# A cross-attention whose contexts are also laid out turned by the host, without turns on TensorE, and with GpSimd rounding the context rows

**Trace summary.** The page is one execution under the profiler, slowest core; times in us unless marked ns, Lnnn a source line. Parts: engine busy times, 40 slices in busy tenths (PEclk is TensorE's granted clock), DMA queues, the critical chain, the costliest instruction groups (busy, mean ns, idle before and its releaser), DMA issues. The chain is left out here.

```text
span 1754.9 us, 43816 instructions
## 1 busy us (share of the span) xinstructions
PE 1711.3 (98%) x14394; PEld 1492.7 (85%) x14394; DVE 1095.1 (62%) x2457; ACT 1055.0 (60%) x2675; POOL 764.1 (44%) x787
## 2 busy tenths in 40 slices
PE   7999999999999999999999999999999899998997
PEld 5888898888888898989898989888887688885886
DVE  5666666666666666666666666666665488884222
ACT  4667575666666666666665756566665476773221
POOL 3616252534344352526162626253433366664243
PEclk8999999999999999999999999999999999999999
DMA  4303131312212121213030303131220466664682
GB/s 148 92 13 97 31 81 34 72 49 57 58 48 64 42 73 33 76 30 83 22 90 16 96 24 85 36 74 37 68 56 8 123 185 197 194 190 137 216 324 71
DMA packets 110174, 150.56 MB, mean 86 GB/s; under 512 B 27912, under 2 KB 75788, under 8 KB 109648
## 3 DMA queue, kind: packets, MB, share of 16 engines
q1 hardware_dynamic: 103568, 135.97, 27.4%
q0 software_dynamic: 4480, 12.14, 1.8%
q10 hardware_dynamic: 1984, 0.92, 0.2%
HBM read 113.49 MB, written 37.04 MB: 86 GB/s over the span
## 5 line engine op out<-in xcount | busy, mean ns | idle before, releaser
L385 POOL TENSOR_TENSOR cs<-craw,cs 128x512 fp32r<-128x512 f32 x128 | 165.6, 1294 | 656.3 <-ACT cs L472 656.3
L677 PE MATMUL s_bank<-ct,qu 128*128 128x258 f32 x3072 | 432.4, 290 | 1.1 <-ACT prob L483 1.1
L677 PEld LDWEIGHTS s_bank<-ct,qu 128*128 128x128 f32 x3072 | 386.9, 190 | 24.9 <-issue 18.6
L483 ACT ACTIVATE prob<-s_bank,negmax 128x257 f32<-128x257 f32 x512 | 242.4, 476 | 242.5 <-DVE negmax L575 238.1
L677 PE MATMUL u_bank<-pt,cs 128*128 128x512 f32 x1536 | 379.4, 395 | 0.2 <-ACT pt L447 0.2
L677 PEld LDWEIGHTS u_bank<-pt,cs 128*128 128x128 f32 x1536 | 280.0, 188 | 58.9 <-ACT pt L447 0.5
L575 DVE TENSOR_REDUCE negmax<-s_bank 128x1 f32<-128x257 f32 x512 | 209.1, 419 | 192.4 <-PE s_bank L677 192.4
L390 POOL TENSOR_TENSOR prob<-prob,rinv 128x1024 f32<-128x1024 f32 x112 | 212.2, 1894 | 102.5 <-DVE rinv L579 100.9
L552 DVE TENSOR_TENSOR pt<-pt_bank,pt 128x512 fp32r<-128x512 f32 x256 | 172.9, 680 | 0.1
L571 DVE TENSOR_SCALAR u<-u_bank,c_last_group 128x512 f32<-128x512 f32 x128 | 96.1, 751 | 113.9 <-ACT u L466 113.8
L378 POOL TENSOR_TENSOR craw<-craw,clast 128x512 f32<-128x512 f32 x126 | 161.0, 1283 | 0.0
(11 more groups left out here) (177 smaller groups left out, 2689.4 us busy)
## 6 DMA issues: line engine op xcount, KB each, us to landing
craw<-in_ctx SPq DMA_DIRECT2D x128, 256.0 KB, 2.7
w_expert<-in_w_ffn SPq DMA_DIRECT2D x32, 768.0 KB, 6.6
clast<-in_ctx SPq DMA_DIRECT2D x128, 128.0 KB, 3.2
buf_d<-empty_rows SPq DMA_DIRECT2D x16, 642.5 KB, 6.0
rows<-buf_d SPq DMA_DIRECT2D x32, 257.0 KB, 3.5
v_d<-v_sb SPq DMA_DIRECT2D x16, 272.0 KB, 3.7
v_bd<-v_d SPq DMA_DIRECT2D x64, 68.0 KB, 2.3
x_next<-in_x SPq DMA_DIRECT2D x16, 256.0 KB, 2.7
```

The costliest lines, as they stand in the source:

```text
L385: pool.tensor_tensor(cs[:, s, 1, :, :], craw[:, b % CS, :, :], fp(cs[:, s, 0, :, :]), ALU.subtract).then_inc(c_split, 1)
L483: nc.scalar.activation(prob[:, b % 2, r, :], bank_of(("s", b, r))[:, 0:LK], ACT.Exp, bias=negmax[:, b % 2, r:r + 1], accum_out=rowsum[:, b ...
L677: mm = pe.matmul(out, w, m, start=first and i == 0, stop=last and i == len(terms) - 1)
```

**Old kernel.**

| what | before |
|---|---|
| time, median of 3 (lowest to highest) | 1755.62 us (1753.06 to 1756.14) |
| the profiled execution: its own time, its span | 1756.7 us, 1754.9 us |
| TensorE matmuls busy | 1711.3 us (98%) |
| TensorE weight loads busy | 1492.7 us (85%) |
| VectorE busy | 1095.1 us (62%) |
| ScalarE busy | 1055.0 us (60%) |
| GpSimd busy | 764.1 us (44%) |
| 16.00 to 1395.00 us (cross-attention): matmuls, weight loads, GpSimd busy | 1365.14, 1197.08, 573.57 us |
| the same stretch: granted clock, share of the DMA engines | 0.99, 0.21 |

**Reference program.**

```
x = x + cross(layernorm(x), ctx)            # x (128, 32, 256), ctx (128, 257, 256)
# cross(Q, C):
q = einsum("bsm,hmk->bhsk", Q, W_Q)
k = einsum("bsm,hmk->bhsk", C, W_K)
v = einsum("bsm,hmv->bhsv", C, W_V)
attn = softmax(einsum("bhqk,bhsk->bhqs", q, k) / 8)
heads = einsum("bhqs,bhsv->bhqv", attn, v)
return concat(heads) @ W_O
x = x + self_attention(layernorm(x))        # not touched
x = x + mixture_of_32_experts(x)            # not touched
```

**Modification.** The host lays each context out a second time, turned (`ctx_t`: features on partitions, 256 rows in the order of the kernel's chunks, then the last row twice), and also the last rows and W_K. The kernel loads the turned context of each batch into `traw` (2 buffers, 264 KB a load), and ScalarE and VectorE make the high and low parts of `ct` from there. The turns of contexts, of W_K and of the last rows on TensorE are gone, and the scores no longer have the last row subtracted; column 256 holds it instead of zero. ScalarE makes the high part of `ct` at the start of a batch instead of its end, and VectorE the low part after the second row maximum instead of after the reciprocal. The high part of `cs` is written by GpSimd, ahead of the remainder that it takes. The ring `m` has two contexts' places fewer, and the tail of the bookkeeping follows.

```diff
@@ -33,6 +33,9 @@
 GB = 8
 
 CS = 4
+
+CT = 2
+LT = LK + 1
 GT = GB * SQ
 G = NB // GB
 RT = H * SQ // P
...
@@ -97,7 +93,9 @@
         def _(sp):
             sp.dma_start(ident[:, :], ins["ident"]).then_inc(const_in, 16)
             sp.dma_start(wq_raw[:, 1, :], ins["wq"]).then_inc(wq_in, 16)
-            sp.dma_start(wk[:, :], ins["wk"]).then_inc(wk_in, 16)
+            sp.dma_start(wkt_raw[:, 1, :], ins["wk"]).then_inc(wk_in, 16)
+            for b in range(2):
+                sp.dma_start(traw[:, b, :, :], ins["ctx_t"][b]).then_inc(t_in[b], 16)
             for b in range(2):
                 sp.dma_start(clast[:, b, :], ctx_rows[b:b + 1, LM * D:LK * D].partition_broadcast(P)).then_inc(l_in[b], 16)
                 sp.dma_start(craw[:, b, :, :].rearrange("p c d -> p (c d)"),
...
@@ -116,24 +114,17 @@
             pool.wait_ge(half_set, 1)
             pool.wait_ge(moments, 1)
             pool.tensor_tensor(rstd[:, :, :], mean_var[:, :, 1:2], half[:, :, :], ALU.pow).then_inc(rstd_done, 1)
-            for b in range(2):
-                pool.wait_ge(l_in[b], 16)
-                pool.wait_ge(c_in[b], 16)
-                pool.tensor_tensor(craw[:, b], craw[:, b], clast[:, b, :].unsqueeze(1).broadcast_to([P, KC, D]), ALU.subtract)
 
         @block.scalar
         def _(act):
             nc.scalar.dma_start(x_in[:, :, :], x_rows[0]).then_inc(x_ld, 16)
-            nc.scalar.dma_start(cx[:, :], ins["ctx"][:, LM, :]).then_inc(cx_in, 16)
+            nc.scalar.dma_start(cxt[:, :, :], ins["c_last_t"]).then_inc(late_in, 16)
             act.wait_ge(wq_in, 16)
             nc.scalar.activation(wq[:, 0, :], wq_raw[:, 1, :], ACT.Copy, scale=DK ** -0.5).then_inc(wq_hi, 1)
             act.wait_ge(x_turned, 1)
             nc.scalar.activation(xnt[:, 0], x_ps[:, :], ACT.Copy).then_inc(xnt_hi, 1)
-            for n in range(NP // PP):
-                act.wait_ge(wk_turned, n + 1)
-                nc.scalar.activation(wkt[:, 0, n * PP:(n + 1) * PP, :].rearrange("p a d -> p (a d)"), wk_ps[n][:, :], ACT.Copy).then_inc(wk_hi, 1)
-            act.wait_ge(cx_turned, 1)
-            nc.scalar.activation(cxt[:, :, :].rearrange("p c b -> p (c b)"), c_ps[:, 0:KC * NB], ACT.Copy)
+            act.wait_ge(wk_in, 16)
+            nc.scalar.activation(wkt[:, 0, :, :].rearrange("p a d -> p (a d)"), wkt_raw[:, 1, :], ACT.Copy).then_inc(wk_hi, 1)
 
         @block.vector
         def _(dve):
...
@@ -339,11 +315,13 @@
                         if not (first and b < CS):
                             sp.wait_ge(c_split, g * GB + b - CS + 1)
                             sp.sem_inc(passed_sp, 1)
-                            sp.wait_ge(*filled(*turned_before(g, b)))
-                            sp.sem_inc(passed_sp, 1)
                         sp.dma_start(craw[:, b % CS, :, :].rearrange("p c d -> p (c d)"),
                                      ctx_rows[bass.ds(g * GB + b, 1), 0:LM * D].rearrange("b (p n) -> (b p) n", p=P)
                                      ).then_inc(c_in[b % CS], 16)
+                        sp.wait_ge(ct_lo, g * GB + b - CT + 1)
+                        sp.sem_inc(passed_sp, 1)
+                        sp.dma_start(traw[:, b % CT, :, :].rearrange("p c k -> p (c k)"),
+                                     ctx_t_rows[bass.ds(g * GB + b, 1)].rearrange("b p n -> (b p) n")).then_inc(t_in[b % CT], 16)
                     if b == 1:
 
                         if not first:
...
@@ -381,6 +359,9 @@
             def split_c(g, b):
 
                 s = b % 2
+                pool.wait_ge(*filled(*two_ago(g, b, "u")))
+                pool.sem_inc(passed, 1)
+                pool.tensor_copy(cs[:, s, 0, :, :], craw[:, b % CS, :, :]).then_inc(c_hi, 1)
                 pool.wait_ge(c_hi, g * GB + b + 1)
                 pool.tensor_tensor(cs[:, s, 1, :, :], craw[:, b % CS, :, :], fp(cs[:, s, 0, :, :]), ALU.subtract).then_inc(c_split, 1)
 
...
@@ -426,11 +407,10 @@
                     if b == LB - 2:
                         rstd_next(g)
 
-            pool.memset(fp(ct[:, :, :, :, LM:LM + 2]), 0.0).then_inc(pad_set, 1)
-
-            pool.sem_inc(c_less, 2)
-
-            pool.wait_ge(late_in, 16 * 2)
+            subtract(0, 0)
+            subtract(0, 1)
+
+            pool.wait_ge(late_in, 16 * 3)
             pool.tensor_copy(wo[:, 0, :], wo_raw[:, 1, :]).then_inc(wo_split, 1)
             pool.wait_ge(wo_split, 1)
             pool.tensor_tensor(wo[:, 1, :], wo_raw[:, 1, :], fp(wo[:, 0, :]), ALU.subtract).then_inc(wo_split, 1)
...
@@ -453,7 +433,9 @@
                 high(g, qu[:, 0, :, :, h, :], ("d", h), d_hi)
 
             def ct_high(g, b):
-                high(g, ct[:, b % 2, 0, :, 0:LM], ("ct", b), ct_hi)
+                act.wait_ge(t_in[b % CT], (g * (GB // CT) + b // CT + 1) * 16)
+                act.wait_ge(*filled(*scored_before(g, b)))
+                nc.scalar.activation(ct[:, b % 2, 0, :, :], traw[:, b % CT, :, :], ACT.Copy).then_inc(ct_hi, 1)
 
             def p_high(g, b):
                 for c in range(KC):
...
@@ -465,12 +447,6 @@
                 act.wait_ge(*filled(g, ("u", b, 0)))
                 nc.scalar.activation(u_rows(b, 0), bank_of(("u", b, 0))[:, :], ACT.Identity, bias=clg[:, 0, b:b + 1]).then_inc(u_act, 1)
 
-            def c_high(g, b):
-                s = b % 2
-                act.wait_ge(c_less, g * GB + b + 1)
-                act.wait_ge(*filled(*two_ago(g, b, "u")))
-                nc.scalar.activation(cs[:, s, 0, :, :], craw[:, b % CS, :, :], ACT.Copy).then_inc(c_hi, 1)
-
             def norm_next(g):
                 act.wait_ge(shift_done, g + 1)
                 for c in range(KC):
...
@@ -491,14 +467,13 @@
                     if b == LB + 1:
                         for c in range(KC):
                             high(g, xnt[:, 0, c, :], ("xt", c), xt_hi)
+                    if b + 1 < GB:
+                        ct_high(g, b + 1)
                     exps(g, b, 0)
                     exps(g, b, 1)
                     p_high(g, b - 1)
-                    c_high(g, b)
                     exps(g, b, 2)
                     exps(g, b, 3)
-                    if b + 1 < GB:
-                        ct_high(g, b + 1)
                     u_take(g, b - 1)
                     if b == LB - 1:
                         norm_next(g)
...
@@ -552,7 +526,8 @@
                 dve.tensor_tensor(out, held(what, out), fp(hi), ALU.subtract).then_inc(empties_of(what), 1)
 
             def ct_low(g, b):
-                low(ct[:, b % 2, 1, :, 0:LM], ct[:, b % 2, 0, :, 0:LM], ("ct", b), ct_hi, g * GB + b + 1)
+                dve.wait_ge(ct_hi, g * GB + b + 1)
+                dve.tensor_tensor(ct[:, b % 2, 1, :, :], traw[:, b % CT, :, :], fp(ct[:, b % 2, 0, :, :]), ALU.subtract).then_inc(ct_lo, 1)
 
             def q_low(g, p):
                 low(qt[:, p % QS, 1, :], qt[:, p % QS, 0, :], ("q", p), q_hi, g * NP + p + 1)
...
@@ -609,6 +584,8 @@
                             low(xnt[:, 1, c, :], xnt[:, 0, c, :], ("xt", c), xt_hi, g * KC + c + 1)
                     maxs(g, b, 0)
                     maxs(g, b, 1)
+                    if b + 1 < GB:
+                        ct_low(g, b + 1)
                     maxs(g, b, 2)
                     p_low(g, b - 1, 0)
                     maxs(g, b, 3)
...
@@ -616,8 +593,6 @@
                     invert(g, b)
                     if b == GB - 1:
                         scale(g, b)
-                    if b + 1 < GB:
-                        ct_low(g, b + 1)
                     if b == LB - 2:
                         stats_next(g)
                     u_take(g, b - 1)
...
@@ -676,16 +650,6 @@
                 for i, (w, m) in enumerate(terms):
                     mm = pe.matmul(out, w, m, start=first and i == 0, stop=last and i == len(terms) - 1)
                 return mm
-
-            def turn_c(g, b):
-                out = bank_of(("ct", b))
-                pe.wait_ge(c_less, g * GB + b + 1)
-                pe.wait_ge(*bank_free(g, ("ct", b)))
-                for d in range(KC):
-                    for c in range(KC):
-                        mm = pe.transpose(out[:, d * LM + c * P:d * LM + (c + 1) * P],
-                                          craw[:, b % CS, c, d * P:(d + 1) * P], ident[:, :])
-                mm.then_inc(fills["m"], 1)
 
             def project_q(g, p):
                 pe.wait_ge(*bank_free(g, ("q", p)))
...
@@ -708,7 +672,7 @@
 
             def scores(g, b, r):
                 if r == 0:
-                    pe.wait_ge(*emptied(g, ("ct", b)))
+                    pe.wait_ge(ct_lo, g * GB + b + 1)
                 if b == 0:
 
                     pe.wait_ge(*emptied(g, ("d", HR * r + 3)))
...
@@ -774,8 +738,6 @@
                     scores(g, b, 1)
                     turn_p(g, b - 1, 0)
                     turn_p(g, b - 1, 1)
-                    if b + 1 < GB:
-                        turn_c(g, b + 1)
                     scores(g, b, 2)
                     scores(g, b, 3)
```

(99 more changed lines are left out.)

1 line of the change is left out of this document (removed).

**Predicted.** TensorE's weight loads were taken to bound cross-attention until another chain binds. About 2.0 us a group, 32 us in all, plus some 2 us at the start made 34 us gained: 1722 us, range 1704 to 1741.

**Effect.** The edit saved 2.2% of the run time.

The kernel after takes 1716.51 us (median of 4, 1715.02 to 1718.50), the kernel before 1755.88 us beside it (median of 4, 1753.06 to 1759.43): 39.4 us less, a ratio of 0.9775 with a 95% interval of 0.9754 to 0.9797. The profiled execution spans 1713.2 us, against 1754.9 us.

The account below looks back on a forecast made before the run.

Parts of the forecast that it names:

- The cap: Plain batch: third score product can't start before the first exponential frees its bank; 0.4 us saved instead of 0.7.
- the sum: All gains counted together: about 2.0 us a group, 32 us in all, plus some 2 us at the start.
- the term of batches 2 to 4: Stretches with scores of these batches: 0.4 us saved in each, counted for batches 1 to 4 of a group.
- Batch 5: Stretch with its scores: only 0.05 us saved, as ScalarE and VectorE normalize x there or no turn is removed.
- The stretch between two groups with batch 1: Scores of batch 1: 0.4 us saved, counted like batches 2 to 4.
- The turn just ahead of that stretch: Turn at the start of the stretch between groups: 0.25 us saved, since the scaling ends only then.
- Batch 6: Stretch with its scores: 0.05 us saved, the same small amount as for batches 5 and 7.
- The start: Start of the kernel: loses 18 turns and two subtractions on GpSimd, some 2 us more saved.
- GpSimd's rounding: Rounding of context rows on GpSimd: 0.5 us a batch, from 1.90 us for four times the columns.
- GpSimd has room for it: GpSimd can take the rounding: its remainder waits 656.3 us in sum for ScalarE's rounding.
- something that might slow GpSimd: VectorE's SBUF reads slow GpSimd: scaled probabilities 0.6 us late in 112 batches, 67 us, 1789 us; slower 0.05.
- the end of a 0.24 us wait: Scores of the next batch no longer start 0.24 us late: six batches of a group, 23 us before the cap.

**Why the prediction was right in sign and mechanism, and what it missed.**

**The main cause.** TensorE bounds the cross-attention, and the change takes from it four turns of each context, 0.47 us of its weight loads, and a short wait ahead of the scores. In a kernel like the one after, but with 127 sets of four turns on TensorE again, which nobody reads, the time was 1742.81 us instead of 1716.51: the turns are worth 26 of the 39 us. The rest is placed by the traces and not taken apart by a run. Against the kernel before, the kernel with the turns put back gains 5.3 us at the start, 4.9 us in the batches in which the wait of 0.24 us ahead of the scores has gone (7.00 us against 7.09), and 6.4 us in the last product of a group and between groups.

**What was no part of it.** With the rounding of the context rows back on ScalarE the batches took what they take after (6.74 us), so relief of ScalarE gave nothing there; the 17 us that this kernel lost lie between groups. There ScalarE stands still when its loop starts again, as it also does, for 9 us, when 28 instructions without work are added to its list. The kernel before had such a long list as well (98 packets in the instruction queue against 28 after). But its first exponential of a pass starts 0.12 us after the maximum that it needs, and the product with the context behind the second stop starts without idle time, so next to none of the 39 us comes from the shorter list.

**The cap was forecast and is there.** The prediction said that of 0.7 us of turns and wait in a plain batch only 0.4 would be gained, since the third score product then waits for the first exponential. Measured are 0.30 to 0.37 us in batches 2 to 4, 16.0 us in all where the sum had 19.2; in the trace after, the third product stood idle 0.21 us for an exponential that ended at 392.74, 0.14 us before the load started. 60 us of turns put back cost only 26 us, and the idle time that ends with the exponential fell from 25.2 to 6.4 us with them. With VectorE's first maximum moved ahead of its half of u these batches went from 6.72 to 6.80 us down to 6.59 to 6.63 us, so it is that chain that binds in them. The kernel as a whole stayed at 1716.84 us, as batches 5 and 7 lost 0.26 and 0.19 us.

**What was mis-sized.** The sum was 34 us and the traces have 43 us up to the last product with the context, so a part of the good agreement is luck: the term of batches 2 to 4 was 3.2 us too large and four others were too small. Batch 5 was put at 0.05 us, as ScalarE normalizes x there; it gained 0.29, since the copy of the turned context takes only 0.62 us and the exponential came less than 0.1 us late. The rows from which the prediction read its 0.4 us are themselves of batch 5: in them the normalization ends 0.37 us ahead of the exponential. The stretch between two groups with batch 1 was put at 0.4 us and gained 0.71; batch 1 alone, with the output projection ahead of it, gained 0.58. The turn just ahead of that stretch was put at 0.25 and gained 0.38. Batch 6 was put at 0.05 and gained 0.07. The start was put at 2 us and gained 4.8: the first product starts 14.89 us into the span instead of about 16.9, and the kernel before had a wait of 0.91 us for `ct` and a second short stretch at a lower granted clock (mean 0.63 from 34 to 37 us and 0.80 from 37 to 40; 0.50, the level of 1.2 GHz, in each of the three us from 35 to 38). There twelve loads of a score product took 2.51 us instead of 1.50. From 31 to 34 us, ahead of it, the matmuls had been busy for 1.72 us; the kernel after, with 1.60 us busy from 28 to 31, kept a granted clock of 1.00 from 22 us on. Which share of the 4.8 us is whose was not separated.

GpSimd's rounding was put at 0.5 us a batch, from a copy of four times the columns; it takes 0.61 us alone and 0.80 us in the mean. That GpSimd has room for it was right: its scaling of the probabilities waits 470.3 us in sum for VectorE.

**What the prediction passed over, though the sign hung on it.** VectorE's low part of the context now reads both operands from SBUF. The prediction named that only as something that might slow GpSimd. It is VectorE that suffers: with both parts of the split back at the end of the batch the kernel took 1848.46 us, 132 us more, because the low part then starts 0.26 us behind GpSimd's scaling and takes 2.18 us instead of 0.71; the score products wait 121.7 us for it. The Trainium skill, "SBUF — State Buffer", section "Who interferes with whom", has a VectorE instruction with two SBUF inputs contend with a GpSimd instruction that reads SBUF, the one that issues second blocked until the first is done. The trace agrees in the main: the low part ends 0.54 us after the scaling, a little less than the 0.71 us that it takes alone. So the move of the split to the early part of the batch, which I counted as the end of a 0.24 us wait, is what let the new layout pay. The late place without that collision was not measured.

**What to carry to other kernels.**

Two savings ahead of the same wait don't add: look for the chain that ends last once TensorE's list gets shorter, here u, the row maximum and the exponential, and count up to it. When an operand moves from PSUM to SBUF, ask what GpSimd runs at that moment; the same instruction can take 0.7 or 2.2 us. And look at where a loss lies before believing its size: the 17 us lost with the rounding back on ScalarE fitted the theory of an overloaded engine, and the trace had them between the groups, where ScalarE's loop starts again.

**What the hardware showed that I had not expected.**

VectorE's `tensor_tensor` of 128x516 in fp32 with both inputs in SBUF took 0.68 to 0.71 us alone, 1.72 us when it started 0.12 us behind a GpSimd operation of 1.28 us, and 2.18 us behind one of 1.9 us; each time it ended some 0.55 us after GpSimd did. Even in the kernel after, with the split at the early place, it takes 0.88 us in the mean. The other way round it is GpSimd that waits: its copy of 128x512 took 0.61 us alone, and 1.08 us when it started 0.11 us behind VectorE's (ends 393.61 and 393.14).

```profile
392.42 0.72 DVE L530 TENSOR_TENSOR ct<-ct_raw,ct 128x516 fp32r<-128x516 f32 x1
392.53 1.08 POOL L364 CAST cs<-craw 128x512 fp32r<-128x512 f32 x1
```

A loop is not free once ScalarE's list for one pass gets long. In the kernel after it started its 14 further passes without a stop. With 28 instructions without work added, or with a copy and its two waits added for each of eight batches, ScalarE stopped 2.7 us at the start of each pass and 0.7 to 0.9 us again a little later, with 70 or 71 more packets of 8 KB in the instruction queue, 5 for each pass. The kernel before had 98 of these packets as well, and its stops lay where TensorE did not wait for them. The Trainium skill, "Runtime: NRT & Kernel Launch", section "Instruction fetch mechanics", says that a taken branch to a target outside the blocks held makes the engine wait for a fetch; the traces agree in kind, with 2.68 us a pass.
